# Single groups through the second chunk, and the first eviction placed ahead of the next statistics

## The diff under test

The border between single groups and pairs moves from group 4 to group 8. On ScalarE both halves of a group of the first chunk are normalised ahead of the next root, and the eviction of step 0 moves ahead of the normalisation of group 4. On VectorE the normalisation of group 3 moves ahead of the statistics of group 4, and the batch statistics of step 0 move ahead of the statistics of group 5.

```diff
--- before.py
+++ after.py
@@ -48,7 +48,7 @@
 NGROUPS = B_ALL // GI
 UNITS = GI * KW
 LNW = GI * KW
-NBATCHES = GPC + (NGROUPS - GPC) // 2
+SINGLE = 2 * GPC
 W1_RING, W2_RING = 3, 3
 M_RING = 11
 
@@ -80,17 +80,17 @@
 
 def batch_of(u):
 
-    return u if u < GPC else GPC + (u - GPC) // 2
+    return u if u < SINGLE else SINGLE + (u - SINGLE) // 2
 
 
 def members(v):
 
-    return [v] if v < GPC else [2 * v - GPC, 2 * v - GPC + 1]
+    return [v] if v < SINGLE else [2 * v - SINGLE, 2 * v - SINGLE + 1]
 
 
 def ahead(u):
 
-    return [i for i in range(u + 1, NGROUPS) if (i - 1 if i <= GPC else max(i - 2, GPC - 1)) == u]
+    return [i for i in range(u + 1, NGROUPS) if (i - 1 if i <= SINGLE else max(i - 2, SINGLE - 1)) == u]
 
 
 def dve_quads(m):
@@ -818,14 +818,18 @@
                 if u > GPC:
                     evict(2 * (u - GPC) - 1)
                     square(2 * (u - GPC) - 1)
+                if u == GPC:
+                    evict(0)
                 if u < NGROUPS:
                     normalise(u, 0)
-                if GPC <= u < NGROUPS + GPC:
+                if u < GPC:
+                    normalise(u, 1)
+                if GPC < u < NGROUPS + GPC:
                     evict(2 * (u - GPC))
                     square(2 * (u - GPC))
                 if u < NGROUPS - 1 and u == members(batch_of(u))[-1]:
                     root(batch_of(u) + 1)
-                if u < NGROUPS:
+                if GPC <= u < NGROUPS:
                     normalise(u, 1)
                 if u == 2:
                     act.wait_ge(p_here, 16 * WQ)
@@ -1024,6 +1028,10 @@
                 closes = u < NGROUPS - 1 and u == members(batch_of(u))[-1]
                 if u > GPC and not closes:
                     finish(2 * (u - GPC) - 1)
+                if u == GPC - 1:
+                    normalise(u)
+                if u == GPC:
+                    finish(0)
                 for i in ahead(u):
                     stats(i, 0)
                     stats(i, 1)
@@ -1031,11 +1039,11 @@
                     finish(2 * (u - GPC) - 1)
                 if NGROUPS <= u < NGROUPS + GPC:
                     turn_y(2 * (u - NGROUPS))
-                if u < NGROUPS:
+                if u < NGROUPS and u != GPC - 1:
                     normalise(u)
                 if closes:
                     invert(batch_of(u) + 1)
-                if GPC <= u < NGROUPS + GPC:
+                if GPC < u < NGROUPS + GPC:
                     finish(2 * (u - GPC))
                 if NGROUPS <= u < NGROUPS + GPC:
                     turn_y(2 * (u - NGROUPS) + 1)
```

## The computation

```python
def _ln_c(v, eps=1e-6):
    m = jnp.mean(v, axis=1, keepdims=True)
    s = jnp.var(v, axis=1, keepdims=True)
    return (v - m) / jnp.sqrt(s + eps)

def _L0_conv_ref(x, P, lam, gamma, beta):
    y = jnp.einsum('bchw,ckh->bckw', x, P)
    y = lam[0] * SQRT_D * y
    y = jnp.where(y >= 0, y, NEG_SLOPE * y)
    mean = jnp.mean(y, axis=(0, 2, 3))
    var = jnp.mean(jnp.square(y), axis=(0, 2, 3)) - jnp.square(mean)
    inv = jax.lax.rsqrt(var + BN_EPS)
    ...

x = x + _L0_conv_ref(_ln_c(x), L0_conv_P, L0_conv_lam, L0_conv_gamma, L0_conv_beta)
t = _to_tokens(x)
t = t + _L0_ffn_ref(_ln_t(t), L0_ffn_gate_w, L0_ffn_gate_b, L0_ffn_weight1, L0_ffn_weight2)
```

## Where the time went without the edit

| what | value |
|---|---|
| median of 3 runs | 1107.07 us (1105.15 to 1109.27) |
| profiled execution | 1104.18 us |
| its span on the slowest core | 1102.3 us |
| span of the other cores | 1089.2 to 1100.0 us |
| VectorE busy over the span | 888.3 us (81%) |
| ScalarE busy | 752.5 us (68%) |
| GpSimd busy | 722.3 us (66%) |
| TensorE matmul busy | 620.5 us (56%) |
| VectorE busy from 0 to 120 us, in slices of 15 us | 5.86, 11.62, 10.58, 10.00, 12.18, 14.57, 15.00, 14.16 |
| share of busy DMA engines, same slices | 0.72, 1.01, 1.01, 0.99, 0.47, 0.66, 0.42, 0.78 |

### Profiler output for the unedited kernel

One profiled execution on the slowest core, in us unless ns is written; L12 is line 12 of the kernel. 1 busy time (PEld: TensorE's weight loads), 2 busy tenths in 40 slices (PEclk: granted clock), 3 DMA queues, 4 the chain that ended last, 5 costly groups with the idle time before them and its releaser, 6 DMA issues.

```text
span 1102.3 us, 37490 instructions; the slowest of 8 cores (1089.2 to 1102.3 us)
## 1 busy us (share of the span) xinstructions
PE 620.5 (56%) x14241; PEld 506.6 (46%) x14241; DVE 888.3 (81%) x1977; ACT 752.5 (68%) x1463; POOL 722.3 (66%) x1640
## 2 busy tenths in 40 slices
PE   0036545556554464455565566357788777676463
PEld 0035445545454464454554545346777764343221
DVE  5789999999999999999999988878989971111184
ACT  2669999999999999999999997244656552000010
POOL 3868899989989989999889893046767660000000
PEclk9997876765678668787676555567989898878697
DMA  8965565465475474565556510056666748999899
GB/s 271 262 222 201 195 231 224 163 235 227 156 258 204 174 280 179 203 244 213 180 224 229 181 57 4 3 96 131 151 132 151 139 129 300 313 319 318 269 347 345
DMA packets 70079, 224.77 MB, mean 204 GB/s; under 512 B 4300, under 2 KB 8268, under 8 KB 69772
## 3 DMA queue, kind: packets, MB, share of 16 engines
q1 hardware_dynamic: 58156, 187.77, 49.0%
q0 software_dynamic: 4608, 16.78, 9.1%
q10 hardware_dynamic: 7136, 17.83, 4.7%
HBM read 196.15 MB, written 26.08 MB: 202 GB/s over the span
## 4 chain that ended last, share of the span: by engine, by line
DVE 25%; DMA 24%; PE 15%; ACT 15%; issue 11%; POOL 7%; ACTq 1%; DVEq 1%; SPq 0%; POOLq 0%
DVE arena_s L969 12%; DMA arena_g<-rest_tiles 9%; ACT arena_g L810 8%; DMA arena_w<-weight 6%; DVE arena_s L1004 6%; PE ps L567 4%; POOL arena_g L1189 4%; DMA arena_w<-rest_tiles 3%; DMA arena_g<-own_x 3%; ACT pooled L777 3%; PE ps L662 2%; ACT arena_w L777 2%; DVE arena_g L1017 2%; PE ps L747 2%; DMA arena_g<-own_tiles 2%
## 5 line engine op out<-in xcount | busy, mean ns | idle before, releaser
L581 PE MATMUL ps<-arena_g,arena_w 64*64 64x128 f32 x5376 | 247.0, 352 | 213.4 <-ACT arena_w L777 89.7
L581 PEld LDWEIGHTS ps<-arena_g,arena_w 64*64 64x64 f32 x5376 | 226.5, 181 | 236.0 <-issue 235.9
L1189 POOL TENSOR_SCALAR arena_g<-arena_w,arena_s 128x128 f32<-128x128 f32 x568 | 245.4, 459 | 4.4 <-POOL arena_s L1181 4.4
L1189 POOL TENSOR_SCALAR arena_g<-arena_g,arena_s 128x128 f32<-128x128 f32 x568 | 244.9, 455 | 0.5 <-POOL arena_s L1181 0.5
L810 ACT ACTIVATE arena_g<-arena_w,arena_s 128x128 f32<-128x128 f32 x448 | 180.6, 488 | 18.4 <-POOL arena_s L1181 18.3
L810 ACT ACTIVATE arena_g<-arena_g,arena_s 128x128 f32<-128x128 f32 x448 | 180.1, 490 | 5.6 <-POOL arena_s L1181 5.5
L969 DVE BATCH_NORM_STATS2 arena_s<-arena_g 128x6 f32<-128x256 f32 x512 | 169.9, 409 | 13.0 <-DMA arena_g<-rest_tiles 10.2
L969 DVE BATCH_NORM_STATS2 arena_s<-arena_w 128x6 f32<-128x256 f32 x512 | 169.8, 407 | 12.2 <-DMA arena_w<-rest_tiles 12.2
L567 PE MATMUL ps<-arena_g,arena_w 32*32 32x128 f32 x5632 | 112.1, 364 | 81.4 <-ACT pooled L777 54.0
L1004 DVE BATCH_NORM_STATS2 arena_s<-arena_w 128x6 f32<-128x512 f32 x224 | 136.0, 668 | 2.8 <-ACT arena_w L777 2.8
L567 PEld LDWEIGHTS ps<-arena_g,arena_w 32*32 32x32 f32 x5632 | 88.0, 123 | 103.2 <-issue 95.8
(11 more groups left out here) (153 smaller groups left out, 1017.2 us busy)
## 6 DMA issues: line engine op xcount, KB each, us to landing
arena_g<-rest_tiles SPq DMA_DIRECT2D x28, 2048.0 KB, 14.3
arena_w<-rest_tiles SPq DMA_DIRECT2D x27, 2048.0 KB, 8.9
arena_w<-weight SPq DMA_DIRECT2D x32, 1024.0 KB, 13.5
arena_g<-own_x POOLq DMA_DIRECT2D x31, 512.0 KB, 5.9
out<-arena_g ACTq DMA_DIRECT2D x31, 512.0 KB, 12.8
arena_w<-own_tiles SPq DMA_DIRECT2D x4, 2048.0 KB, 9.0
arena_g<-own_tiles SPq DMA_DIRECT2D x4, 2048.0 KB, 12.0
m_scratch<-arena_w SPq DMA_DIRECT2D x16, 512.0 KB, 3.1
```

Source lines behind the costliest of these rows:

```text
L581: last = pe.matmul(half[2 * S * c:2 * S * c + 2 * S, at:at + 2 * COLS - 1:2], both[rows, j * QUADS + q, :], z[g % 2][rows, :, :, (4 * q + ...
L1189: last = pool.tensor_scalar(home(n)[:, k, :, :], raw(n)[:, k, :, :], r[:, s:s + 1], nmr[:, s:s + 1], ALU.mult, ALU.add)
```

## Measured

Run time stayed within half a per cent, up by 0.28%.

The changed kernel takes 1110.39 us (median of 20 runs) against 1108.08 us for the kernel before, ratio 1.0028 with a 95% interval of 1.0017 to 1.0039: slower by about 3 us. The ratio is estimated over all runs and is not the quotient of the two medians, which is 1.0021. The profiled execution after took 1109.59 us, with a span of 1108.0 us on its slowest core (core 2) and 1094.6 us on its fastest.

The account below looks back on a forecast made before the run. The prediction took VectorE to bound the kernel from about 60 to near 640 us: +5.8 + 3 - 4.7 = +4, about -1 for group 3's normalising, net some +3 us, at 1110 us, range 1103 to 1115.

Parts of the forecast that it names:

- VectorE bounds the phase: From about 60 us to near 640 us VectorE limits the kernel, busy 196.96 of 200 us; only its prologue idle time counts.
- TensorE would start at 57: First matmuls start once group 4's statistics, root and small copy are done: at 57 instead of 67.27 us.
- the batch statistics of step 0 near 63: On VectorE, the finish of the first convolution step can begin near 63 us, after first matmuls and eviction.
- VectorE's wait for them: VectorE idles 5.8 us, from 57.2 to 63, before step 0's batch statistics, now ahead of group 5's statistics.
- The 3.8 us for the first matmuls: TensorE's first batch of matmuls takes 71.08 - 67.27 = 3.8 us, before an eviction of 1.9 us.
- the later evictions would gain little: ScalarE's later evictions gain nothing, waiting behind group 5's statistics and root: the second about 74 as against 75.6 us.
- The waits before the inversions of the second chunk: VectorE meets each single group's own root with small waits, 1 to 1.7 us at two or three: +3 us.
- The 4.7 us of waits that go: Two VectorE waits of the kernel before, 1.90 and 2.82 us, disappear: -4.7 us.
- The 1 us that the forecast gave back: On VectorE, the 1.1 us of group 3's normalising now falls into a wait for data: about -1 us.
- The strongest way to the other side: First chunk's convolutions run undisturbed, VectorE never waits for roots, 2.82 and about 2 us go: 1102; over 0.5% faster, 0.13.

## Review

### Why the forecast time held, and which of its terms did not

The main cause, shown on the chip: on VectorE the batch statistics of the first convolution step (step 0) were placed ahead of the channel statistics of group 5 (a group is 4 images). VectorE is the engine that bounds the first phase. It stood 5.52 us before those batch statistics, waiting for ScalarE's eviction, while 5.3 us of work on group 5 stood behind them in its program. With that one move undone and all else of the change kept, the ratio to the kernel before fell from 1.0028 (1.0017 to 1.0039) to 1.0000 (0.9988 to 1.0012). With that one move added to a kernel that has only the single groups (a root, an inversion and a refinement for each group of the second chunk instead of each pair), it rose from 0.9986 (0.9971 to 1.0002) to 1.0041 (1.0027 to 1.0055).

Where VectorE stands idle between the start of group 4's channel statistics and the start of group 10's, in us on the mean of the 8 cores:

| kernel | idle in all | before the first batch statistics | before the inversions of single groups | other, mostly loads |
|---|---|---|---|---|
| before | 6.0 | 2.8 | 0 | 3.2 |
| changed | 8.5 | 5.5 | 3.0 | 0 |
| changed, with group 5's statistics first again | 4.2 | 0.2 | 3.9 | 0.1 |
| before, with the single groups alone | 3.7 | 0 | 3.2 | 0.5 |
| single groups and VectorE's one move | 10.4 | 8.1 | 2.4 | 0 |

Point by point:

- That VectorE bounds the phase, so that its idle time in the prologue is what counts, held. At the start of group 10's statistics the changed kernel was 3.1 us behind (mean of 8 cores); the median of the whole kernel rose by 2.3 us, from 1108.08 to 1110.39, and the ratio over all runs says 3.1 us. The forecast was 1110, within 1103 to 1115. That range also holds the time of the kernel before, so the time alone says little about the mechanism.
- That TensorE would start at 57 and the batch statistics of step 0 near 63 held: 56.91 and 62.70. VectorE's wait for them was put at 5.8 us and was 5.52. The 3.8 us for the first matmuls were taken from an eviction that followed ScalarE's normalisation without a gap in the kernel before, so they were only an upper bound there; with ScalarE waiting for TensorE in the changed kernel they were 60.72 - 56.91 = 3.8 too. The row of the kernel before that stands ahead of that eviction (71.08):

```profile
68.35 2.81 ACT L810 ACTIVATE arena_g<-arena_w,arena_s 128x128 f32<-128x128 f32 x7 [1.45 <-POOL arena_s L1181]
```

- That the later evictions would gain little held: the second came at 73.48, forecast about 74, before 75.59. ScalarE waited 5.19 us for the statistics of group 5 in front of its root, and the eviction stands behind that root.
- The waits before the inversions of the second chunk, put at 3 us and booked to the single groups, held in their sum and in what brings them: 0.66, 0.66, 1.27 and 0.44, sum 3.03, in the changed kernel (four, where two or three of 1 to 1.7 us were forecast), and 2.4 to 3.9 us in every kernel with single groups.
- The 4.7 us of waits that go was too small, and it was set against the wrong part. From the start of group 4's statistics all 6.0 us of the waits of the kernel before go: the 2.8 before the first batch statistics and 1.8 before group 5's data, which the forecast had, and further 0.4 us before the eviction that follows and 0.95 us before group 10's data. The forecast set the 4.7 against the 5.8 us that the new order costs, which would leave 1.1 us for the order. But they go without that order: with group 5's statistics first again only 0.2 us is left before the first batch statistics and 0.1 us for other waits, and with the single groups alone 0 and 0.5. So the order costs its wait nearly in full: 5.0 us at group 10's start where it was undone (110.0 to 105.0), 7.0 us where it was added (104.28 to 111.25). The single groups pay for their 3 us of waits and bring group 10 forward by 2.6 us (106.84 to 104.28).
- The 1 us that the forecast gave back for normalising group 3 ahead of group 4's statistics did not come. With both halves of a group ahead of the root, a cost to which the forecast gave no term, VectorE waits 1.60 and 2.57 us before the inversions of groups 2 and 3. Group 4's statistics start at 50.6 instead of 49.1 us (mean of 8 cores) with 1.1 us more work done, so 0.4 us were lost where 1 was to be won. Over all profiled kernels they start at 50.3 us in the five with this part of the change and at 48.9 us in the three without it, which puts the loss at 0.2 to 0.4 us. Part of the new waits took the place of waits for data (2.02 us before group 3's statistics) and for parameters (3.2 us), and with the first chunk's part alone the ratio was 0.9998 (0.9987 to 1.0009): no gain and no loss.
- Added up with what was measured: 5.5 + 3.0 - 6.0 + 0.4 + 0.3 (two more inversions) = 3.2 us, where 5.8 + 3 - 4.7 - 1 = 3.1 was forecast and 3.1 us was found. The total came out because the waits that go were 1.3 us more than forecast and the first chunk gave 1.4 us less. That is luck, and the two errors hid each other.
- The strongest way to the other side, 1102 us, in which VectorE never waits for roots and the waits that go are all won, did not come: VectorE waited 7.2 us for roots. No kernel reached it. The best, single groups alone, has a ratio of 0.9986, while 1102 from 1107 would be 0.9955, and VectorE waits for roots there too.

The Trainium skill, in Perfetto Trace Analysis, section Optimization Strategies, says that the goal in general is to keep the matmul engine as highly used as possible. An earlier first matmul is not yet that: here TensorE started 10.4 us earlier (67.27 to 56.91), then waited 10.64 us, and the kernel was slower. The same page's section Optimization Strategy says to find the gaps of the engine being optimised and what releases it; the 5.52 us gap and its releaser, the eviction, are what the runs confirm.

The Trainium skill, in PSUM — Partial Sum Buffer, section Engine vs sequencer instructions, says that the queues of ScalarE, VectorE and GpSimd are strictly first in, first out. The trace agrees: VectorE stays idle for 5.52 us, from 57.2 us, although the statistics of group 5 stand one place behind. With those statistics put first, they started between 55.5 and 57.7 us on all 8 cores, after waits for data of 0.6 us at most.

What stays open: with group 5's statistics first again, group 10 starts 1.8 us ahead of the kernel before, and the time is not below it. From 110 to 640 us VectorE waited 11.7 us there on the mean of the cores and 8.5 us in the kernel before, nearly all for loads; with single groups alone it was 8.6 us and in the changed kernel 9.8 us. It varies from 0.9 to 15.5 us between the cores of the changed kernel alone, and no run separates chance from cause. Each of these figures comes from one profiled execution; the changed kernel, profiled a second time, has group 10's start at 109.8 instead of 110.0 us and waits of 10.5 instead of 9.8 us from 110 to 640 us.

### What to carry to other kernels

On an engine that bounds a stage and runs its program in order, bringing a consumer forward helps only if its data comes before the work it overtakes could be done: compare the arrival with the length of that work (here an eviction 5.5 us away and 5.3 us of ready work). Read the gain of a change in program order at a point where the bounding engine has done the same work in both kernels, not at the first event that comes early. And when a sum of several terms comes out right, a kernel with each part alone still shows whether the terms do.

### What the runs showed of the hardware

GpSimd's small steps of the refinement take 0.2 to 0.3 us, but one that coincides with VectorE's scaling of the convolution matrices takes about as long as that. Both kernels show it; first the kernel before:

```profile
46.88 2.36 DVE L1055 TENSOR_SCALAR arena_w<-arena_g,lam_of 128x4096 f32<-128x4096 f32 x1
```

```profile
46.48 0.25 POOL L1178 TENSOR_TENSOR arena_s<-arena_s 128x32 f32<-128x32 f32 x1
46.89 2.42 POOL L1180 TENSOR_SCALAR arena_s<-arena_s 128x32 f32<-128x32 f32 x1 [0.16 <-POOL arena_s L1178]
```

and after, where VectorE's instruction runs from 46.54 for 2.35 us:

```profile
46.52 0.22 POOL L1184 TENSOR_SCALAR arena_s<-arena_s 128x32 f32<-128x32 f32 x1 [0.17 <-POOL arena_s L1182]
46.88 2.12 POOL L1186 TENSOR_TENSOR arena_s<-arena_s 128x32 f32<-128x32 f32 x1
49.16 0.29 POOL L1188 TENSOR_SCALAR arena_s<-arena_s 128x32 f32<-128x32 f32 x1 [0.16 <-POOL arena_s L1186]
```

It is a different step of the refinement in each, and in each it ends just after VectorE's instruction does (46.89 + 2.42 = 49.31 and 46.88 + 2.12 = 49.00, against 49.24 and 48.89). In both kernels the refined scalars of group 3 come some 2 us later for it. The Trainium skill, in SBUF — State Buffer, section SBUF: two separate sides, says that VectorE in a mode that uses two ports and GpSimd share one pair of ports, and that the second to come is blocked until the first is through; the two coincidences agree with it, and no run here was made to test it.
